# Rebuilding the chain of maxima of the first head group, and the order of outputs, low parts and sums in the last one, in a graph-attention kernel

**Profiler page.** The page is one execution under the profiler, slowest core; times in us unless marked ns, Lnnn a source line. Parts: engine busy times, 40 slices in busy tenths (PEclk is TensorE's granted clock), DMA queues, the critical chain, the costliest instruction groups (busy, mean ns, idle before and its releaser), DMA issues.

```text
span 408.6 us, 4870 instructions; the slowest of 8 cores (406.3 to 408.6 us)
## 1 busy us (share of the span) xinstructions
PE 388.5 (95%) x1802; PEld 319.0 (78%) x1802; DVE 273.7 (67%) x406; ACT 177.8 (44%) x323; POOL 209.9 (51%) x134
## 2 busy tenths in 40 slices
PE   6899996899999999999999999999999999899994
PEld 6688874688888888788888888888888888677783
DVE  2567879774857378784766468686585657987536
ACT  4624314544536232752526132771615232745622
POOL 0674822776675920766372930579090941664340
PEclk9999999999999999999999999999999999999999
DMA  7930100102010211100000003010000001000000
GB/s 187 332 124 0 54 26 0 54 0 77 2 51 2 51 52 53 26 28 0 0 2 0 0 12 93 26 37 16 2 0 1 2 19 32 2 0 0 2 0 26
DMA packets 7926, 14.19 MB, mean 35 GB/s; under 512 B 864, under 2 KB 1376, under 8 KB 7904
## 3 DMA queue, kind: packets, MB, share of 16 engines
q1 hardware_dynamic: 7904, 13.90, 11.6%
HBM read 13.63 MB, written 0.26 MB: 34 GB/s over the span
## 4 chain that ended last, share of the span: by engine, by line
PE 83%; DVE 7%; POOL 3%; DMA 2%; ACT 2%; issue 2%; SPq 0%; DVEq 0%; ACTq 0%
PE ring L537 21%; PE ring L539 20%; PE ring L538 20%; PE ot_acc L537 7%; PE ot_acc L539 7%; PE ot_acc L538 7%; DMA scores<-operands 2%; POOL pt L459 1%; DVE running_max L747 1%; DVE scores L740 1%; POOL xr L426 1%; PE ring L660 1%; DVE pt L792 1%; POOL bias L431 1%; DVE tt L718 1%
## 5 line engine op out<-in xcount | busy, mean ns | idle before, releaser
L459 POOL TENSOR_TENSOR pt<-scores,pt 128x512 fp32r<-128x512 f32 x52 | 80.6, 1576 | 113.6 <-ACT pt L508 113.5
L718 DVE SCALAR_TENSOR_TENSOR tt<-ring,tt 128x512 fp32r<-128x512 f32 x72 | 49.6, 691 | 40.9 <-ACT tt L495 40.2
L495 ACT ACTIVATE gt<-ring 128x512 fp32r<-128x512 f32 x56 | 33.2, 595 | 95.9 <-PE ring L539 95.9
L718 DVE SCALAR_TENSOR_TENSOR gt<-ring,gt 128x512 fp32r<-128x512 f32 x56 | 38.5, 691 | 51.5 <-ACT gt L495 51.4
L495 ACT ACTIVATE tt<-ring 128x512 fp32r<-128x512 f32 x72 | 42.9, 597 | 67.7 <-PE ring L539 67.6
L447 POOL TENSOR_TENSOR running_sum<-running_sum,scores 128x1024 f32<-128x1024 f32 x24 | 57.5, 2397 | 16.0 <-DVE pt L792 15.1
L740 DVE TENSOR_TENSOR scores<-ring,bias 128x512 f32<-128x512 f32 x64 | 43.6, 690 | 16.0 <-PE ring L539 12.7
L537 PE MATMUL ring<-qt,wk_split 128*128 128x512 f32 (+1 forms) x132 | 51.8, 393 | 2.0 <-DVE qt L718 2.0
L537 PE MATMUL ring<-pt,xr 128*128 128x512 f32 x128 | 50.2, 392 | 2.0 <-POOL pt L459 2.0
L537 PE MATMUL ot_acc<-tt,wv_split 128*128 128x512 f32 x128 | 50.8, 397 | 0.8 <-DVE tt L718 0.6
L538 PE MATMUL ring<-qt,wk_split 128*128 128x512 f32 (+1 forms) x132 | 51.0, 387 | 0.0
(11 more groups left out here) (119 smaller groups left out, 626.4 us busy)
## 6 DMA issues: line engine op xcount, KB each, us to landing
raw<-operands SPq DMA_DIRECT2D x28, 256.0 KB, 2.8
scores<-operands SPq DMA_DIRECT2D x15, 256.0 KB, 9.7
bias<-adj SPq DMA_DIRECT2D x8, 256.0 KB, 10.8
y<-x_res SPq DMA_DIRECT2D x1, 256.0 KB, 2.7
out<-y SPq DMA_DIRECT2D x2, 128.0 KB, 1.7
```

Of the source, the lines that this page charges most:

```text
L459: nc.gpsimd.tensor_tensor(pt[:, c, 1, :], scores[:, chunk_slot(s, c), :], pt[:, c, 0, :].bitcast(F32), ALU.subtract).then_inc(pt_ready["po ...
L495: nc.scalar.activation(dst[0], src, ACT.Copy, scale=factor).then_inc(hi_ready, 1)
L718: nc.vector.scalar_tensor_tensor(out=dst[1], in0=src, scalar=factor, in1=dst[0].bitcast(F32), op0=ALU.mult, op1=ALU.subtract).then_inc(ban ...
```

**Old kernel.**

- time, median of 3 runs: 411.12 us (410.07 to 411.82)
- the profiled execution: its time: 410.39 us
- its span on the slowest core: 408.6 us (cores: 406.3 to 408.6)
- TensorE matmul busy (PE): 388.5 us, 95%
- VectorE busy (DVE): 273.7 us, 67%
- ScalarE busy (ACT): 177.8 us, 44%
- GpSimd busy (POOL): 209.9 us, 51%
- a 128x512 low part of a probability on GpSimd, mean of 52: 1576 ns
- a 128x512 subtraction of the shift on VectorE, mean of 64: 680 ns
- a matmul over 512 columns: about 390 ns each, pipelined

**Computes.**

```python
def _L0_gnn_ref(x, spatial_encoding, edge_encoding, Wq, Wk, Wv, Wout):
    h = Wq.shape[1] // d                      # 8 heads, n = 2048, d = 256
    scale = d ** (-0.5)
    q = (x @ Wq).reshape(h, n, d)
    k = (x @ Wk).reshape(h, n, d)
    v = (x @ Wv).reshape(h, n, d)
    a = jnp.einsum('hnd,hmd->hnm', q, k) * scale
    a = a + spatial_encoding + edge_encoding  # both are adj
    mask = spatial_encoding == 0.0
    a = jnp.where(mask, -1000000.0, a)
    a = jax.nn.softmax(a, axis=-1)
    a = jnp.where(mask, 0.0, a)
    out = jnp.einsum('hnm,hmd->hnd', a, v)
    out = out.transpose(1, 0, 2).reshape(n, h * d)
    return out @ Wout

x = _layernorm(x + _L0_gnn_ref(x, adj, adj, Wq, Wk, Wv, Wout), axis=-1)
```

**Patch.** The order of loads and of the list of items is changed in the first and the last pair of heads. In the first pair the queries and first group products are begun with high parts alone, both heads go through one chain of maxima behind the last scores, the low probabilities of step 0 go from GpSimd to VectorE, and three small computations (counts, floor, masked argument) go from VectorE to ScalarE and GpSimd. In the last two pairs the first half of each of the four outputs ("start") is computed as soon as the first half of the weighted sum is split, the low probabilities of step 12 go to VectorE, GpSimd adds the exponentials of a step only after the low parts of the next one, and the last sums and denominators stand ahead of the last low part ("ot", last, 1).

```diff
@@ -40,17 +40,17 @@
-LOADS = ([("xt", 0), ("wq", 0), ("xt", 1)] + [("wk", b) for b in range(BLOCKS)] + [("wv", 0), ("wv", 1)]
-         + [("early", 2), ("early", 3), ("xr", 0), ("xr", 1), ("xt", 2), ("xt", 3)] + [("wv", b) for b in (2, 3)]
-         + [("wout", 0)] + [("wv", b) for b in range(4, BLOCKS)])
+LOADS = ([("xt", 0), ("wq", 0), ("wk", 0), ("xt", 1)] + [("wk", b) for b in range(1, BLOCKS)]
+         + [("early", 2), ("early", 3), ("xr", 0), ("xr", 1), ("wv", 0), ("wv", 1), ("xt", 2), ("xt", 3)]
+         + [("wv", b) for b in (2, 3, 4, 5)] + [("wout", 0), ("wv", 6), ("wv", 7)])
 for _h in (2, 4):
-HOMES = ([("slot", 5 + n) for n in range(11)] + [("raw", 0), ("raw", 1)] + [("slot", 8 + n) for n in range(4)]
-         + [("raw", n % 2) for n in range(len(LOADS) - 17)])
-DVE_SPLITS = [("xt", 0), ("wq", 0), ("xt", 1), ("wk", 0)] + [("xt", h) for h in range(4, HEADS)]
+HOMES = [("slot", 5 + n) for n in range(11)] + [("slot", 12 + n) for n in range(4)]
+HOMES += [("raw", n % 2) for n in range(len(LOADS) - len(HOMES))]
+DVE_SPLITS = [("xt", 0), ("wq", 0), ("xt", 1), ("wk", 0), ("wk", 1)] + [("xt", h) for h in range(4, HEADS)]
 BOTH = (0, 1)
...
@@ -103,21 +103,19 @@
     g = [groups_of(s) for s in range(GROUPS + 1)]
-    items = splits(("xt", 0), ("wq", 0), ("xt", 1)) + [wk[0], ("q", 0, 0), wk[1], ("q", 0, 1), wk[2]]
-    items += [g[0][0], wk[3], g[0][1], wk[4], g[0][2], ("mask", 0), wk[5], g[0][3], ("mask", 1)]
-    items += [g[1][0], wk[6], g[1][1], wk[7], g[1][2], g[1][3], ("mask", 2), ("mask", 3)]
+    items = splits(("xt", 0), ("wq", 0)) + [("q", 0, 0), wk[0], ("first", 0)] + splits(("xt", 1)) + [wk[1], ("q", 0, 1)]
+    items += [("first", 1), wk[2], g[0][0], g[0][1], wk[3], g[0][2], wk[4], ("mask", 0), g[0][3], wk[5], ("mask", 1)]
+    items += [g[1][0], wk[6], ("mask", 2), g[1][1], wk[7], ("mask", 3), g[1][2], g[1][3]]
     items += scores_of(0) + [("count", 0), ("count", 1)]
-    items += g[2] + [("mask", 4), ("mask", 5)] + splits(("wv", 0), ("wv", 1), ("early", 2), ("early", 3))
-    items += scores_of(1) + [("count", 2), ("count", 3)]
-    items += g[3] + [("mask", 6), ("mask", 7)] + splits(("xr", 0), ("xr", 1))
-    items += scores_of(2) + [("count", k) for k in range(4, CHUNKS)]
-    items += [("q", 1, 0), ("q", 1, 1), ("floor",)]
-    items += [("s", 3, 0, 0), ("peak", 3, 0, (0,)), ("s", 3, 1, 0), ("peak", 3, 1, (0,)), ("fold", 0, (0,)),
-              ("s", 3, 0, 1), ("peak", 3, 0, (1,)), ("s", 3, 1, 1), ("top", 0, (0,)), ("peak", 3, 1, (1,)),
-              ("fold", 0, (1,))]
-    items += [g[4][0], ("shift", 0, (0,)), ("cut", 0, 0), ("cut", 0, 1), ("exp", 0, 0), g[4][1], ("exp", 0, 1)]
-    items += halves(0, 0, 1) + [("top", 0, (1,)), g[4][2], ("shift", 0, (1,)), ("cut", 0, 2), ("cut", 0, 3)]
-    items += splits(("xt", 2), ("xt", 3)) + [g[4][3], ("exp", 0, 2), ("exp", 0, 3)] + halves(0, 2, 3)
+    items += [g[2][0], ("mask", 4), g[2][1], ("mask", 5), g[2][2]] + splits(("early", 2)) + [g[2][3]]
+    items += splits(("early", 3)) + scores_of(1) + [("count", 2), ("count", 3)]
+    items += [g[3][0], ("mask", 6), g[3][1], ("mask", 7), g[3][2]] + splits(("xr", 0)) + [g[3][3]] + splits(("xr", 1))
+    items += scores_of(2) + [("count", k) for k in range(4, CHUNKS)] + [("floor",)]
+    items += scores_of(3) + [("fold", 0, BOTH)] + splits(("wv", 0))
+    items += [("q", 1, 0), ("q", 1, 1), ("top", 0, BOTH), g[4][0], ("shift", 0, BOTH)] + splits(("wv", 1))
+    items += [("arg", 0)] + [("cut", 0, c) for c in range(4)] + [("exp", 0, 0), ("exp", 0, 1)] + halves(0, 0, 1)
+    items += [("rest", *g[4][0]), ("exp", 0, 2), g[4][1], ("exp", 0, 3)] + halves(0, 2, 3)
+    items += splits(("xt", 2)) + [g[4][2]] + splits(("xt", 3)) + [g[4][3]]
     return items
...
@@ -131,13 +129,13 @@
                       ("out", p - 2, 0, 0), ("cut", t, 1), ("exp", t, 0), ("out", p - 2, 0, 1), ("cut", t, 2),
-                      ("exp", t, 1)] + halves(t, 0) + [g[0], ("cut", t, 3), ("exp", t, 2)]
-            items += splits(("wout", 2 * p - 3)) + halves(t, 1) + [g[1], ("exp", t, 3)] + halves(t, 2)
+                      ("exp", t, 1)] + splits(("wout", 2 * p - 3)) + halves(t, 0)
+            items += [g[0], ("cut", t, 3), ("exp", t, 2)] + halves(t, 1) + [g[1], ("exp", t, 3)] + halves(t, 2)
             items += [g[2]] + halves(t, 3) + [g[3]]
             items += g
-        items += sums_of(t)
+        items += sums_of(t) + ([("arg", p - 1)] if u == 0 and p > 1 else [])
...
@@ -163,35 +161,42 @@
                 items += splits(("wv", 2 * u + 2), ("wv", 2 * u + 3))
-                if u == 0:
+                if u == 1:
                     items += splits(("wout", 0))
         else:
-            items += [("top", p, BOTH)] + o[:2] + [("shift", p, BOTH), ("cut", t + 1, 0), o[2], ("ot", p - 1, 0),
-                                                  ("exp", t + 1, 0), ("cut", t + 1, 1), o[3], ("ot", p - 1, 1)]
+            items += [("top", p, BOTH), ("denom", p - 1)] + o[:2] + [("shift", p, BOTH), ("cut", t + 1, 0), o[2],
+                                                                     ("ot", p - 1, 0), ("exp", t + 1, 0),
+                                                                     ("cut", t + 1, 1), o[3], ("ot", p - 1, 1)]
     t = last * GROUPS
-    items += [("cut", t, 2), ("exp", t, 1)] + halves(t, 0) + [("denom", last - 1), ("out", last - 1, 0, 0), ("cut", t, 3),
-              ("exp", t, 2)] + halves(t, 1) + [("out", last - 1, 1, 0), ("exp", t, 3)] + halves(t, 2)
-    items += [("out", last - 1, 0, 1)] + halves(t, 3) + [("out", last - 1, 1, 1)]
-    items += splits(("wout", 2 * last), ("wout", 2 * last + 1)) + [("cut", t + 1, c) for c in range(4)]
+    outs = [[("out", p, h, i) for i in range(TILES) for h in range(PAIR)] for p in range(PAIRS)]
+    items += [("exp", t, 1), ("start", last - 1), ("cut", t, 2), ("hi", t, 0), ("lo", t, 0), ("hi", t, 1), outs[last - 1][0]]
+    items += [("lo", t, 1), ("cut", t, 3), ("exp", t, 2), ("exp", t, 3)] + outs[last - 1][1:] + halves(t, 2, 3)
     for t in range(last * GROUPS, STEPS):
         a = transfers(t, 0) + transfers(t, 1)
-        items += sums_of(t)
-        if t < STEPS - 1:
+        if t > last * GROUPS:
+            a = [a[0], a[2], a[1], a[3]]
+        if t == last * GROUPS:
+            items += [("arg", last)]
             for c in range(4):
-                items += [a[c], ("exp", t + 1, c)] + (halves(t + 1, c - 2) if c > 1 else [])
-            items += halves(t + 1, 2, 3) + o
+                items += [a[c], ("cut", t + 1, c)] + ([("exp", t + 1, c - 1)] if c else [])
+            items += [("exp", t + 1, 3)] + halves(t + 1, 0, 1, 2, 3)
+            items += splits(("wout", 2 * last), ("wout", 2 * last + 1)) + sums_of(t) + o
+            items += [("cut", t + 2, c) for c in range(4)]
+        elif t < STEPS - 1:
+            items += [a[0], ("exp", t + 1, 0), a[1], ("exp", t + 1, 1), a[2], ("exp", t + 1, 2), ("hi", t + 1, 0), a[3]]
+            items += [("lo", t + 1, 0), ("exp", t + 1, 3)] + halves(t + 1, 1, 2, 3) + sums_of(t) + o
             if t < STEPS - 2:
         else:
-            items += a + [("sumfold", last), ("sums", last)]
-            items += o[:3] + [("ot", last, 0), o[3], ("ot", last, 1), ("denom", last)]
-    return items + [("out", last, h, i) for i in range(TILES) for h in range(PAIR)]
+            items += sums_of(t) + a + o[:3] + [("ot", last, 0), o[3], ("sumfold", last), ("sums", last), ("denom", last),
+                                               ("start", last), ("ot", last, 1)]
+    return items + outs[last]
...
@@ -201,7 +206,7 @@
 CHAINS = [x[1:] for x in ITEMS if x[0] == "top"]
-DVE_LOWS = (PAIRS - 1) * GROUPS + 1
+LOWS_ON = ["dve" if s == 0 or s >= (PAIRS - 1) * GROUPS else "pool" for s in range(STEPS)]
 assert [x[1] for x in ITEMS if x[0] == "split"] == list(range(len(LOADS)))
...
@@ -422,6 +427,10 @@
                 hi, lo = load_parts(n)
+                if LOADS[n] == ("wv", 0):
+                    pool.wait_ge(max_ready, 1)
+                if LOADS[n] == ("wv", 1):
+                    pool.wait_ge(top_ready, 1)
                 pool.wait_ge(split_hi_ready, n + 1)
...
@@ -442,8 +451,8 @@
                 pool.wait_ge(exp_ready, 4 * (s + 1))
-                if s >= DVE_LOWS:
-                    wait_for_lo(pool, s, 3)
+                if LOWS_ON[s] == "dve":
+                    wait_for_lo(pool, min(s + 1, STEPS - 1) if s else s, 3)
                 nc.gpsimd.tensor_tensor(running_sum[:, :, :, :], slots_of(s, 0) if first else running_sum[:, :, :, :],
...
@@ -459,17 +468,37 @@
+            def find_floor():
+                pool.wait_ge(masked_ready, 1)
+                nc.gpsimd.tensor_scalar(unmasked[:, :], masked[:, :], 0.0, None, ALU.is_equal).then_inc(pool_step, 1)
+                pool.wait_ge(pool_step, 3)
+                nc.gpsimd.tensor_scalar(floor[:, :], unmasked[:, :], NONE, MASKED / 2, ALU.mult, ALU.min
+                                        ).then_inc(floor_ready, 1)
```

(133 more changed lines are left out.)

**Forecast.** TensorE was taken to bound the kernel, busy 388.5 of 408.6 us, so mainly its idle time could go. Terms of minus 1.4, minus 4, minus 1 and plus 0.6 sum to minus 5.8: 405.3 us, between 402.3 and 409.0.

**Outcome.** Change in run time: -2.7%.

The changed kernel took 398.64 us (median of 6 executions, 398.21 to 401.63) against 410.07 us before (median of 5, 409.67 to 411.82; 410.6 with a sixth of 436.81): a ratio of 0.973, 95% interval 0.969 to 0.977.

The account below looks back on a forecast made before the run.

Parts of the forecast that it names:

- Chain of maxima: First group of heads: queries and group products hide TensorE's waits for maximum, fold and low parts; minus 4 us.
- the 3.3 us of waits: Of 7.3 us in the first group, left standing because VectorE must first finish scores, fold and both queries' low parts.
- The half clock: Behind the first group's longest wait, six products come 0.43 us apart instead of 0.23, at about half clock: 1.2 us.
- The collision: Second copy of the maximum took 1.25 us against 0.29; the change holds GpSimd's splits until fold and copy are done.
- Head: At the kernel's start, first-query products cover TensorE's 1.55 us wait for the second query's low part; minus 1.4 us.
- Last pair: Turn to the last pair: half outputs cover a 0.7 us wait, denominators no longer part the shifts; minus 1 us.
- Tail: Kernel's end: cover would remove 0.68 us, but reduction and denominators delay the second low part; plus 0.6 us.

**Why the prediction was right in its direction and wrong in its size.**

**The main cause** of the 11 us is the rebuilt chain of maxima of the first group. From the first score product to the first weighing TensorE needed 62.5 us before and 54.85 after, 7.65 of the 11.0 us by which the median core became faster. Runs show its parts. With the second pair's queries put back in front of the last scores, TensorE waited 2.9 us for the fold and the stage took 57.4 us, 2.5 more (3.9 on the cores whose clock fell to half behind the wait). So 2.5 us are the place of the queries, and 5.1 the rest of what was changed in this stage; all of the 5.1 lies behind the last score product, as up to it the kernel before and this one both take 36.4 us. Of these, the low parts of step 0 are worth 1.5: with them back on GpSimd the stage took that much more. And in the kernel before, holding GpSimd back until the second copy of the maximum was done made the stage 1.4 us shorter, so at least that had been lost to the two engines meeting. The last number belongs to another kernel and is no term of the sum; what running both heads through one chain brings by itself was not isolated.

**Chain of maxima, forecast minus 4 us: minus 7.65, mis-sized, and the largest miss.** The mechanism was named rightly: queries and group products cover fold, reduction and copy, and the copy is no longer stretched. The step that failed is the 3.3 us of waits that the prediction left standing out of 7.3, because VectorE must first finish scores and fold and makes both queries' low parts ahead of the reduction. TensorE waited 0.21 us after the change. VectorE's low parts did run there, from 59.07 to 60.45, but TensorE had the transposition and nine group products to do until 62.05, and the copy was done at 61.71. With nothing left standing the sum would have been 7.3, near the 7.65 measured. That the low parts of step 0 go to VectorE, which the prediction did not price (it has the waits for them among the 7.3), is worth 1.5 us.

**The half clock, counted with 1.2 us in those 7.3.** In the kernel before, seven cores ran a handful of products at half clock behind the 2.8 us wait (granted 0.66 to 0.70 in 68:73 or, on core 4, 0.50 in 70:73), and core 6 did not (1.00). All eight took 62.5 us. On core 6 TensorE reached the transfers early and waited there for GpSimd's low parts, 2.35 us where core 4 waited 1.07:

```profile
75.33 0.47 PE L537 MATMUL ring<-pt,xr 128*128 128x512 f32 x1 [2.35 <-POOL pt L459]
```

The sum of 7.3 us stands for either core, as what one loses to the clock the other loses to a longer wait. But the fall itself cost nothing there, since another engine set the next start; with the wait shortened to 1.8 us by holding GpSimd back, four cores fell and three did not, and again the stage was the same. With the queries in front and fast low parts nothing else waits behind, and the fall costs 1.4 us. Pricing the clock on its own, without asking what comes next on the path, was wrong in the kernel before.

**The collision.** The prediction read the 1.25 us copy as a meeting with GpSimd and credited GpSimd's held splits with ending it. GpSimd in the kernel before, core 4:

```profile
68.93 2.54 POOL L459 TENSOR_TENSOR pt<-scores,pt 128x512 fp32r<-128x512 f32 x2 [15.04 <-ACT pt L508]
```

The copy started at 69.10, 0.17 us behind the first of these two instructions of 1.27 us, and ended at 70.35, 0.15 behind its end. With GpSimd held back until the copy was done, the copy took 0.29 us; in that run a 128x2 operation took 0.16 us just ahead of a GpSimd instruction and 1.28 us when it started 0.03 us behind one. So the collision is shown. The reading of the holds was wrong: with GpSimd's two waits taken out the kernel takes the same time (ratio 0.972 against 0.973) and the copy the same 0.43 us, because the low parts left GpSimd and the order on ScalarE keeps the second split away from the copy. The Trainium skill, SBUF — State Buffer, section "SBUF: two separate sides", says that VectorE and GpSimd share a port pair which the one that starts first holds for its whole instruction, if VectorE's runs in a 2-port mode or reads two inputs from SBUF. The trace agrees in that the copy ended with the GpSimd instruction, and that 128x512 subtractions with one input in PSUM, two in 1.27 us beside a GpSimd split, kept their pace.

**Head, forecast minus 1.4 us: wrong, it gave nothing (+0.3).** The prediction covered a wait of 1.55 us for the second query with products of the first. That wait was read on the slowest core, and none of the other seven had it. They reached the first score product at 21.3 to 23.0 us, not 23.6. The new order loads the first weight block ahead of the second head's x, so the second query no longer fills the time in which the first is split, and TensorE waits there on every core (before, on two cores for over 1 us, 1.33 and 1.48):

```profile
9.29 0.71 PE L583 MATMUL ring<-qt,wk_split 128*128 128x256 f32 x4 [1.50 <-DVE qt L803]
```

One wait was taken away on one core and one of 1.5 us put in on all.

**Middle, no term at all: minus 1.35 us.** 1.1 of it is in two places, at about 166 and 261 us before, where the step from a group product to a pair's third output product was 0.78 us instead of 0.23; after, it is 0.23 (2 x 0.55). Timelines of the kernel before, core 0, TensorE and GpSimd:

```profile
165.78 0.39 PE L539 MATMUL ring<-qt,wk_split 128*128 128x512 f32 x1
166.56 0.36 PE L537 MATMUL ring<-wout_split,tt 128*128 128x256 f32 x1 [0.40 <-issue]
165.18 1.28 POOL L426 TENSOR_TENSOR wout_split<-raw,wout_split 128x512 fp32r<-128x512 f32 x1 [0.23 <-ACT wout_split L490]
```

The view names no releaser, but this output reads the weight whose low part GpSimd ends at 166.46, 0.10 us before it starts; at 261 the two are 0.10 apart again (261.16 and 261.26). The change moves the split of that weight one item ahead. It then ends 1.1 us before the output starts (157.28 and 158.34), and the gap is gone. No run moves this item alone.

**Last pair, forecast minus 1 us: minus 3.2, mis-sized.** With the old last pair behind the new first one the stage took 51.4 us instead of 48.3. The 0.7 us at the second half of the weighted sum was covered as forecast: from the first output to the first transfer of step 12 it is 3.0 us instead of 3.9. But 2.3 us more came behind it, for which the forecast had no term, though it had seen 2.2 us of idle time in 340:370. From there to the first weighing of step 13 it is 1.35 us less: TensorE had waited 0.5 and 0.2 us for GpSimd's low parts of step 12, and waits 0.3 for VectorE's now. From there to the fourth pair's first output it is 0.9 us less, which was not traced to single waits.

**Tail, forecast plus 0.6 us: plus 0.9.** The mechanism is the one forecast. Between the half outputs TensorE still waits 0.65 us for the second low part, which VectorE makes behind the reduction and the denominators. With the denominators moved behind that low part the tail was 9.3 us instead of 9.9; with the old last pair 9.2. The change gives away 0.6 us here that one move takes back.

**What to carry to other kernels.**

Price a chain of small dependent steps by what can stand between them on the engine that sets the time, and then ask which engine comes last: here 12 query products and 9 group products stand where TensorE had waited 4.8 us for a fold and two copies, and it waits 0.2. Measure the stage on all cores between two milestones with the same work. The stages agreed to 0.1 us on eight cores while the times of executions spread over 3 us, and the slowest core's waits in the head were not those of the others. Before crediting a wait in the code with an effect, look in the trace what it holds back, and whether anything hangs on that: one of the two here held a split back by 6 us, the other nothing, and the time was the same without them.

**What the runs showed of the hardware.**

After one and the same wait of 2.93 us, TensorE's clock fell to half on four cores of the run with the queries in front and stayed full on four. The granted clock in 60:70 was 0.83 on core 4 and 1.00 on core 6 (0.50 in 64:66 on core 4), and the products over 512 columns were 0.42 us apart against 0.23. The Trainium skill, TensorE: Matmul & The Clock Gate, section "What's actually happening", names two levels, 1.2 and 2.4 GHz; the granted clocks of 0.50 and 1.00 agree with it. Behind the 2.77 us wait of the kernel before it fell on seven cores of eight, and with that wait at 1.8 us on four.

In the head, products at about half the pace explain most of the slowest core. On core 7 of the profiled execution the first two dozen products over 256 columns, from 6.34 to 13.7 us, came 0.21 us apart instead of 0.12; its first score product started at 25.3 us instead of 22.3, and the 3 us stayed to the end (398.9 against 396). In the run with the queries in front, a core that began its first product as late (6.37 against 6.34) but at the full pace reached its first score product at 22.98, so about 2.3 of the 3 us are the pace. The granted clock reads 1.00 in this stretch, so that it is the half clock is argued from the distances alone. Timeline of TensorE, core 7:

```profile
13.26 0.41 PE L587 MATMUL ring<-qt,wk_split 128*128 128x256 f32 x1
13.47 0.41 PE L588 MATMUL ring<-qt,wk_split 128*128 128x256 f32 x1
13.68 0.57 PE L583 MATMUL ring<-xt,wq_split 128*128 128x256 f32 x2
14.10 0.28 PE L587 MATMUL ring<-xt,wq_split 128*128 128x256 f32 x1
14.21 0.28 PE L588 MATMUL ring<-xt,wq_split 128*128 128x256 f32 x1
```

One core in eight showed it so fully in three of the six profiled executions with the new head, and one in one of the two with the old: which core it meets changes from run to run.
